# Channel convolutions and sign planes from GpSimd and ScalarE to VectorE, with TensorE's and ScalarE's early work in another order

**Profile.** The page is one execution under the profiler, slowest core; times in us unless marked ns, Lnnn a source line. Parts: engine busy times, 40 slices in busy tenths (PEclk is TensorE's granted clock), DMA queues, the critical chain, the costliest instruction groups (busy, mean ns, idle before and its releaser), DMA issues.

```text
span 187.0 us, 3593 instructions; the slowest of 8 cores (181.9 to 187.0 us)
## 1 busy us (share of the span) xinstructions
PE 148.8 (80%) x1395; PEld 106.3 (57%) x1396; DVE 115.5 (62%) x247; ACT 95.3 (51%) x197; POOL 68.2 (37%) x150
## 2 busy tenths in 40 slices
PE   0006997997789999879999994999999999899320
PEld 0006396443364984348874561986868996478200
DVE  0598999759969379774778328719351367410463
ACT  2784976899999892612205602332286312443101
POOL 3004786989899860678870000000004000000000
PEclk9999996999999999999999997599999996999975
DMA  5899994999960000399999910000000000000000
GB/s 148 239 291 330 235 149 92 237 274 219 152 105 0 4 4 0 86 264 194 263 249 184 323 77 0 4 0 4 0 2 0 4 0 0 4 0 0 0 0 28
DMA packets 5248, 19.45 MB, mean 104 GB/s; under 512 B 720, under 2 KB 1552, under 8 KB 4624
## 3 DMA queue, kind: packets, MB, share of 16 engines
q1 hardware_dynamic: 3504, 14.84, 27.5%
q0 software_dynamic: 1728, 4.39, 15.2%
HBM read 23.49 MB, written 0.13 MB: 126 GB/s over the span
## 4 chain that ended last, share of the span: by engine, by line
PE 58%; DVE 15%; ACT 13%; DMA 9%; issue 3%; SPq 1%; DVEq 0%; ACTq 0%
PE ps L427 15%; PE ps L489 8%; ACT arena L905 7%; DMA arena<-in_w_in 6%; PE ps L849 4%; PE ps L454 4%; DMA arena<-in_w_qr 4%; DVE arena L1256 2%; PE ps L830 2%; PE ps L608 2%; PE ps L688 2%; PE ps L546 2%; PE ps L713 2%; ACT U L905 2%; PE ps L819 2%
## 5 line engine op out<-in xcount | busy, mean ns | idle before, releaser
L908 ACT ACTIVATE arena<-ps 128x512 f32<-128x512 f32 (+3 forms) x33 | 15.3, 523 | 15.8 <-PE ps L694 6.2
L905 ACT ACTIVATE arena<-arena 128x512 f32<-128x512 f32 (+3 forms) x24 | 14.8, 640 | 11.0 <-DVE arena L1253 6.8
L489 PE MATMUL ps<-arena,dmat 128*32 128x384 bf16 (+2 forms) x264 | 14.9, 348 | 1.8 <-DVE arena L1256 1.8
L1673 POOL TENSOR_TENSOR arena<-arena 128x512 f32<-128x512 f32 (+1 forms) x3 | 2.8, 931 | 36.2 <-ACT arena L905 35.9
L454 PE MATMUL ps<-arena,cdiag 128*128 128x512 f32 x32 | 14.4, 595 | 2.0 <-DVE arena L1253 2.0
L1256 DVE TENSOR_SCALAR arena<-rep,consts 128x1536 bf16<-128x1536 bf16 (+2 forms) x21 | 12.9, 648 | 1.7 <-PE ps L489 1.6
L462 PE MATMUL ps<-wst,ones 128*128 128x1 f32 x4 | 0.9, 292 | 15.1 <-ACT arena L905 15.1
L1689 POOL DMA_DIRECT2D rep<-in_idx x12 | 7.0, 593 | 15.6 <-DMA arena<-in_w_out 8.1
L908 ACT ACTIVATE w_lut<-ps 128x460 f32<-128x460 f32 (+2 forms) x10 | 5.2, 525 | 12.2 <-PE ps L489 12.1
L1406 DVE SCALAR_TENSOR_TENSOR arena<-arena,params 128x512 f32<-128x512 f32 x12 | 11.5, 1006 | 0.0
L1673 POOL TENSOR_TENSOR s<-s 128x16 f32<-128x16 f32 (+2 forms) x42 | 10.3, 264 | 2.4 <-DVE s L1467 0.9
(11 more groups left out here) (281 smaller groups left out, 388.7 us busy)
## 6 DMA issues: line engine op xcount, KB each, us to landing
w_o<-in_w_o SPq DMA_DIRECT2D x2, 2048.0 KB, 11.5
arena<-in_w_q SPq DMA_DIRECT2D x1, 2048.0 KB, 23.4
rep<-in_idx POOLq DMA_DIRECT2D x4, 384.0 KB, 22.5
rep<-in_idx POOLq DMA_DIRECT2D x4, 345.0 KB, 10.8
rep<-in_idx POOLq DMA_DIRECT2D x4, 343.0 KB, 9.8
arena<-in_w_in SPq DMA_DIRECT2D x1, 1288.0 KB, 10.4
arena<-in_x SPq DMA_DIRECT2D x2, 512.0 KB, 8.1
U<-in_w_uqT SPq DMA_DIRECT2D x1, 768.0 KB, 13.0
```

The source lines that it names most:

```text
L489: last = mmul(ps[32 * g:32 * g + 32, bank[("w", c)], 0:w], dmat[:, 1 if signs else 0, m, p, :], plane[:, g, :], start=(m == 0 and p == 0), ...
L905: return nc.scalar.activation(out_, in_, func, **kw_)
L908: return nc.scalar.activation(out_, in_, ACT.Copy)
L1673: return g_.tensor_tensor(o, a, b_, op)
```

**Timings so far.**

- median of the runs: 188.4 us (188.28 to 189.27)
- the profiled execution's own time: 188.8 us
- its span on the slowest core: 187.0 us (the other cores 181.9 to 183.7)
- busy share PE, DVE, ACT, POOL: 80%, 62%, 51%, 37%
- chain that ended last, by engine: PE 58%, DVE 15%, ACT 13%, DMA 9%, issue 3%
- mean granted TensorE clock, cores 0 to 7: 0.973, 0.958, 0.953, 0.964, 0.955, 0.958, 0.944, 0.949

**Computes.**

```python
# mixer: x quantised to 8 bits, weights to -1, 0, 1; q = bitlinear(rmsnorm(x), in_proj_w)
z, xBC, dt = split(q)                      # 512, 768 (512 + B 128 + C 128), 8
xBC = silu(causal_conv1d(xBC, conv_w, conv_b))     # 4 taps for each channel
dt = softplus(dt + dt_bias)
h = h * exp(dt * A) + (dt * x) * B         # scan over 256 positions
y = (einsum(h, C) + D * x) * silu(z)
x = layernorm(x + bitlinear(rmsnorm(y), out_proj_w))
x = layernorm(x + cross_attention(x, ctx))         # latent keys and values, rope, window mask
w = lut[idx]                               # a table of 16 values, 688 x 256 indices, three times
x = layernorm(x + (silu(x @ w_gate.T) * (x @ w_up.T)) @ w_down.T)
# second layer: diagonal state space, cross attention, 8-bit float linear
```

**Patch.** GpSimd's two channel convolutions (chunk 3 of the first half, chunk 0 of the second) go: VectorE does three chunks of each half and TensorE two. Sign planes are left to ScalarE for steps 0 to 3 only; steps 4 to 7 are made by VectorE's comparison. TensorE does 52 products of the identity with itself ahead of the first weight sum, the first convolution ahead of the second weight sum, and the input products of the second half in two parts around two convolutions; both G products come ahead of the second half's transposes. On VectorE one scaling of the second half comes ahead of the exponent chain (`sp_ln` to `cum`). ScalarE takes the first evacuation earlier, and the Sign pair of w_out, a weight evacuation and the sines later. The home `q1` now belongs to step index 7 instead of 8. At the entry of the first feed-forward TensorE does four and two weight steps instead of three and one.

```diff
-PE_CONV = ((4, 2), (4, 3))
-DVE_CONV = ((0, 1), (1, 2))
-POOL_CONV = ((3,), (0,))
-SILU_ORDER = ((4, 2, 3, 0, 1), (4, 3, 1, 2, 0))
+PE_CONV = ((4, 2), (4, 2))
+DVE_CONV = ((3, 0, 1), (3, 0, 1))
+SILU_ORDER = ((4, 2, 3, 0, 1), (4, 2, 3, 0, 1))
 DIAGS = (4, 2, 3)
-CHUNKS = ((4, 3, 2, 0, 1), (4, 2, 0, 1, 3))
+CHUNKS = ((4, 3, 2, 0, 1), (4, 2, 3, 0, 1))
...
-SIGN_STEPS = 8
+SIGN_CHUNKS = (0,)
+SIGNED = [i for i in range(WSTEPS) if i // PLANES in SIGN_CHUNKS]
+PLANED = [i for i in range(WSTEPS) if i // PLANES not in SIGN_CHUNKS]
...
-        HOME = (["own", "gate", "U0", "U1", "q0", "down", "own", "gate"] + ["q1", "U0", "U1", "late2", "gate"]
+        HOME = (["own", "gate", "U0", "U1", "q0", "down", "own", "q1"] + ["gate", "U0", "U1", "late2", "own"]
...
             pe.wait_ge(done["consts"], 1)
             pe.wait_ge(done["identb"], 1)
+            keep_warm(52)
             weight_sum(0)
             quantised_in(0)
             pe.wait_ge(done["winq"], 1)
             pe.wait_ge(done["qT"], 1)
-            conv_channels(0)
+            conv_channels(0, CHUNKS[0])
...
+            pe.wait_ge(done["cdiag"], 1)
+            convolve(0, 4)
             weight_sum(1)
...
-            pe.wait_ge(done["cdiag"], 1)
-            convolve(0, 4)
             convolve(0, 2)
...
-            def decays():
+            def masked_decays():
...
-            conv_channels(1)
-            weights(2)
+            conv_channels(1, CHUNKS[1][:2])
+            masked_decays()
+            weights(1)
+            convolve(1, 4)
             decays()
+            convolve(1, 2)
+            conv_channels(1, CHUNKS[1][2:])
...
-            convolve(1, 4)
-            weights(2)
             keys_by_queries(0)
             convolved(0)
-            convolve(1, 3)
+            keys_by_queries(1)
+            weights(3)
...
 
             states_out(0)
-            keys_by_queries(1)
             convolved(1)
             states_out(1)
...
-            weights(3)
-            x_transposed(2, x_b, 0, 1)
+            weights(4)
+            x_transposed(2, x_b, 0, 2)
...
-            sign_pair(le_in[:, :, 0:DI], w_inq[:, :, 0:DI], w_in[:, :, 0:DI], 0)
-            for n in range(2):
...
+            sign_pair(le_in[:, :, 0:DI], w_inq[:, :, 0:DI], w_in[:, :, 0:DI], 0)
+            wql_out(0)
+            evacuated(4)
+            wql_out(1)
...
             fn(qst[:, 4, OWN:OWN + 1], ps[:, bank["own"], S:S + 1], ACT.Copy, scale=0.5).then_inc(done["z_inv"], 1)
-            sign_pair(le_out[:, :, :], w_outq[:, :, :], w_out[:, :, :], 1)
-
...
-            evacuated(4)
-            signs(2)
+            signs(1)
             evacuated(2)
             act.wait_ge(done["sp_floor"], 1)
             fn(row[:, 0, :], rowt[:, 2, :], ACT.Ln).then_inc(done["ln_dt"], 1)
-            signs(3)
+            signs(2)
...
-            convolved(1, SILU_ORDER[1][:1])
-            weights_out(0)
+            sign_pair(le_out[:, :, :], w_outq[:, :, :], w_out[:, :, :], 1)
             by_queries_out(0)
+            convolved(1, SILU_ORDER[1][:2])
             act.wait_ge(done["winq"], 1)
             for i in range(4):
                 tokens_out(i)
-            act.wait_ge(done["s4_rot"], 1)
-            link(fn(s4[:, 7, :], s4[:, 6, :], ACT.Abs))
-            fn(s4[:, 9, :], s4[:, 6, :], ACT.Sin)
-            fn(s4[:, 10, :], s4[:, 7, :], ACT.Sin, scale=-1.0, bias=eps[:, 3:4])
-            signs(2)
-            convolved(1, SILU_ORDER[1][1:])
             by_queries_out(1)
+            signs(1)
+            convolved(1, SILU_ORDER[1][2:])
...
-            signs(1)
+            weights_out(0)
+            act.wait_ge(done["s4_rot"], 1)
+            link(fn(s4[:, 7, :], s4[:, 6, :], ACT.Abs))
+            fn(s4[:, 9, :], s4[:, 6, :], ACT.Sin)
+            fn(s4[:, 10, :], s4[:, 7, :], ACT.Sin, scale=-1.0, bias=eps[:, 3:4])
...
             floored = chain(ts(rowt[:, 1, :], rowt[:, 0, :], par("dt_bias"), ALU.add, 0.0, ALU.max))
             convolve(0, range(1, 2))
+            scaled_in(1, CHUNKS[1][:1])
...
-            scaled_in(1, CHUNKS[1][:2])
+            scaled_in(1, CHUNKS[1][1:2])
             convolve(0, range(2, TAPS))
             scaled_in(1, CHUNKS[1][2:])
...
             convolve(1, range(2, TAPS))
+            score_rows(1)
             dve.wait_ge(done["w_signs"], 2)
             tt(w_outq[:, :, :], w_outq[:, :, :], le_out[:, :, :], ALU.add).then_inc(done["woutq"], 1)
...
-            score_rows(1)
             dve.wait_ge(mm["xtok"], NK)
             v.tensor_copy(xtok[:, NK - 1, :], ps[:, bank[("xtok", NK - 1)], :]).then_inc(done["xtok_last"], 1)
-            planes(2)
+            planes(4)
...
-            planes(2)
+            planes(3)
...
-            planes(2)
+            planes(4)
...
-            planes(5)
+            planes(6)
             residual(2, "o0", x_a)
             ln_apply(2, x_b, xr[:, :])
-            planes(4)
+            planes(2)
...
-            for h in range(2):
-                if h:
-                    pool.wait_ge(done["preC"], 1)
-                    convolve(cvt[:, :, :], cvc[:, :, :], lambda q: prec[:, :, q:q + Q], CC, done["convC"])
-                    replicated(1)
-                    s4_rotation()
-                for c in POOL_CONV[h]:
-                    pool.wait_ge(done["xpre"], chunk_at(h, c))
-                    pool.wait_ge(done["x_ss"], 2)
-                    pool.wait_ge(done["x_q"], 2)
-                    convolve(cv[:, c, h * 512:(h + 1) * 512].rearrange("p (b t) -> p b t", b=2), pool_t.rearrange("p (b t) -> p b t", b=2),
-                             lambda q: xpre[:, c, :, q:q + S], c, done["pool_conv"])
-
+            pool.wait_ge(done["preC"], 1)
+            convolve(cvt[:, :, :], cvc[:, :, :], lambda q: prec[:, :, q:q + Q], CC, done["convC"])
+            replicated(1)
+            s4_rotation()
```

More of the change, by code:

```diff
@@ L307, in decoder @@
         E = sb("E", [P, NH, Q])
-        pool_t = sz[:, :]
         krt = rowt[:, 0:2, :]
@@ L373, in decoder @@
                  "qT", "scB", "xpre", "preC", "convC", "dt", "sp_floor", "sp_ln", "evac", "cum", "conv", "silu", "siluC", "z",
-                 "xtok", "xtok_last", "G", "exp", "M", "pool_conv", "ln_dt", "own", "y2", "y_ss", "y_var", "y_rs", "y_q", "yqT",
+                 "xtok", "xtok_last", "G", "exp", "M", "ln_dt", "own", "y2", "y_ss", "y_var", "y_rs", "y_q", "yqT",
                  "kvc", "krr", "wql", "WVO", "mask0", "sum", "xT", "ql", "rope", "sub0", "exp0", "p0", "p0T", "latT",
@@ L441, in quantised_in, with conv_channels @@
                 last.then_inc(mm["scB"], 1)
-            def conv_channels(h):
-                for c in CHUNKS[h]:
+            def conv_channels(h, cs):
+                for c in cs:
                     k = claim(("xbc", h, c), (done["xpre"], chunk_at(h, c)))
@@ L480, in weights @@
                     bank[("w", c)] = 6 if c >= 2 and c % 2 == 0 else 7
-                    signs = i < SIGN_STEPS
+                    signs = i in SIGNED
                     if signs:
-                        pe.wait_ge(done["sign"], i + 1)
+                        pe.wait_ge(done["sign"], SIGNED.index(i) + 1)
                     else:
-                        pe.wait_ge(done["plane"], i - SIGN_STEPS + 1)
+                        pe.wait_ge(done["plane"], PLANED.index(i) + 1)
                     plane = plane_at(i)
@@ L491, in weights, with keep_warm @@
                     last.then_inc(mm["w"], 1)
+            warmed = []
+            def keep_warm(n):
+                spot = ps[:, 7, (len(warmed) % 4) * P:(len(warmed) % 4 + 1) * P]
+                warmed.append(n)
+                for i in range(n):
+                    mmul(spot, identb[:, :], identb[:, :], start=(i == 0), stop=(i == n - 1))
             pe.wait_ge(done["consts"], 1)
             pe.wait_ge(done["identb"], 1)
+            keep_warm(52)
             weight_sum(0)
@@ L554, in decays @@
                          causalb[:, :].unsqueeze(1).to_broadcast([P, NH, Q]), start=True, stop=False)
+            def decays():
                 pe.wait_ge(done["cum"], 2)
@@ L628, in values_out @@
                     last.then_inc(mm["WVO"], 1)
[L630 to L637, removed]
             weights(4)
@@ L920, in signs @@
             def signs(n):
-                for i in range(len(signed), len(signed) + n):
+                for i in SIGNED[len(signed):len(signed) + n]:
                     signed.append(i)
@@ L928, in signs @@
                         act.wait_ge(mm["wql"], 2)
-                    if HOME[i] == "q0":
-                        act.wait_ge(mm["qT"], 2)
+                    if HOME[i] == "late2":
+                        act.wait_ge(done["woutq"], 1)
                     if slot_before(i) is not None:
@@ L1000, in sign_pair, with wql_out, evacuated @@
                 fn(below, w, ACT.Sign, scale=PAST_HALF, bias=wst[:, 6 + j:7 + j]).then_inc(done["w_signs"], 1)
-            sign_pair(le_in[:, :, 0:DI], w_inq[:, :, 0:DI], w_in[:, :, 0:DI], 0)
-            for n in range(2):
```

(49 more changed lines are left out.)

**After the run.** New time over old: 0.985, so faster.

The changed kernel took 185.94 us (185.55 to 186.76) against 188.77 for the kernel before on the same chip, a ratio of 0.985 [0.981, 0.989]. It is faster by 1.5%, inside the predicted range and 2.3 us above the predicted 183.6. The profiled execution took 185.75 us, with a span of 183.9 us on the slowest core. The other cores took 180.1 to 183.6; before they took 181.9 to 183.7 beside one of 187.0. In these two executions the median core did not gain: 182.75 us before, 182.9 after. In the later runs of both kernels side by side (the last experiment), as the ratio counts them, it gained about 1 us: 181.3 against 182.2.

What follows compares the result with a forecast made beforehand. Up to the first normalisation a relay of engines (ScalarE, TensorE, VectorE) was taken as the bound, with VectorE the limit after the change. Terms 3.4 + 1.0 + 0.4 = 4.8 us, 188.4 to 183.6 us, range 180.3 to 187.2.

Steps and rivals of the forecast that it cites:

- 3.4 us in the first mixer: Up to the first normalisation: VectorE takes y near 65.2 us instead of 68.63, a gain of 3.4 us.
- 1.0 us from the load of w_qr: At the first normalisation: the load, issued earlier, no longer binds in its last stretch, 1 us more.
- 0.4 us at the feed-forward entry: At the feed-forward entry: two more weight steps stand in the pauses, an estimated 0.4 us.
- SiLUs 3.5 us earlier: ScalarE in the first mixer: two sign planes fewer ahead of the exponentials make the SiLUs 3.5 us earlier.
- the last at 59.92 us (59.5 was forecast): VectorE in the first mixer: its last tap of the second half falls near 59.5 us.
- no wait for G: VectorE in the first mixer: the 3.25 us it waited for ScalarE's G count against its 8.1 us of added work.
- put y at 65.2 us: End of the first mixer: with VectorE as the limit, y is taken near 65.2 us instead of 68.63.
- put its issue 8 us earlier: Load of w_qr: it asks for weight step eight, ahead of y's quantisation, so its issue comes some 8 us earlier.
- The early identity products: Start of the kernel: they fit ahead of the first weight sum and give nothing where VectorE is the limit.
- GpSimd's convolutions slow VectorE's taps: VectorE's convolutions: a tap takes 0.69 us, but 1.02 us while GpSimd convolves; 1.3 us from taps at full rate.
- The slower outcome: VectorE becomes the single chain from 30 to 66 us and planes delay y: 191 us; chance of slower 0.06.
- the first taps: VectorE's two added convolution channels: an estimated 0.6 us for each first tap, within 5.3 us for both channels.

Runs made afterwards that it cites:

- the last experiment: The changed kernel run once more, unaltered, beside the one without the early identity products on another chip: 184.21 us, ratio 0.984 to the kernel before.

**Why the prediction came out on the right side and 2.3 us low.**

The kernel was forecast at 183.6 us from 188.4 and measured 185.94 beside 188.77. The forecast summed 3.4 us in the first mixer, 1.0 us from the load of w_qr and 0.4 us at the feed-forward entry. The sum has the right sign, and the time lies in its range, but by luck: the term that carried the forecast, 3.4 us in the mixer, gave no gain that a run shows, and the smallest one, 0.4 us, gave as much as the whole change.

**The main cause is the feed-forward entry.** With four and two weight steps there instead of three and one, and the planes for them ahead of the second residual, the kernel before alone went from 188.75 to 182.54 us, ratio 0.983 [0.974, 0.992]. By the ratio that is 3.2 us, as much as the whole change gives (0.985 [0.981, 0.989]). With the rest of the change and the old entry it took 188.76 us, ratio 1.005 [0.992, 1.018]. The forecast had this term at 0.4 us, from the steps that would fill the pauses. It missed three things, all to be read in the trace before. The third step stood in the pause with its plane not made, so TensorE stopped for 1.8 us there and 0.9 us more before the gate and up products. Behind these stops the 48 products took 5.50 us on two cores and 6.9 to 8.5 on six; with the new entry they take 5.50 on all eight. And two steps fewer stand behind them, 4.9 instead of 5.9 us. For a median core this is 1.2 us ahead of them, 2.05 in them and 1.0 behind.

**The clock is a part of it by itself.** With 28 products of the identity with itself, read by nothing, put into the old pause and nothing moved, the kernel before took 185.20 us beside 188.75, ratio 0.991 [0.986, 0.997], with products of 5.50 us on every core. The granted clock is the number behind the five engines' busy times, on core 5 of the kernel before and then on core 0 of the changed one:

```profile
108.00:114.00 6.00, 3.36 (x54) 1.60 (x53) 4.92 (x12) 1.69 (x5) 0.00 (x0) 0.91 0.00 0
114.00:117.00 3.00, 3.00 (x16) 3.00 (x16) 2.93 (x7) 0.86 (x1) 0.00 (x0) 0.50 0.00 0
117.00:122.00 5.00, 5.00 (x34) 4.90 (x33) 0.63 (x2) 1.32 (x3) 0.00 (x0) 0.72 0.01 3
```

```profile
108.00:114.00 6.00, 6.00 (x54) 4.03 (x54) 1.62 (x4) 1.87 (x5) 0.00 (x0) 1.00 0.52 188
114.00:117.00 3.00, 2.55 (x54) 1.39 (x53) 2.30 (x6) 1.34 (x4) 0.00 (x0) 1.00 0.03 5
117.00:122.00 5.00, 5.00 (x60) 4.44 (x60) 4.83 (x12) 1.91 (x3) 0.00 (x0) 1.00 0.00 0
```

Behind the two stops of the old entry the clock is at 0.50, the 1.2 GHz level, from 114 to 117 us. With the new entry TensorE worked without a stop from 108 to 114, and the clock stays at 1.00, 2.4 GHz. The Trainium skill says in "TensorE: Matmul & The Clock Gate", Part 1, that the default state is throttled and that activity releases it; the trace agrees here, with 0.50 behind the stops and 1.00 without them, while near 153 us the clock fell with TensorE busy (below). The Trainium skill says in the same part that one kernel can meet a different number of slow products from run to run. Here the same program on eight cores met both: 5.50 us on two and up to 8.50 on six. The metric takes the slowest core, so a pause that costs only some cores the clock can still cost the kernel: the slowest core before was one of the six, with 7.95 us.

**The mixer's 3.4 us did not come.** The forecast followed ScalarE and VectorE, and both did what it said: SiLUs 3.5 us earlier, taps of 0.70 us, the last at 59.92 us (59.5 was forecast), no wait for G. The step that failed is the next one: it took VectorE as the limit and put y at 65.2 us. The limit was TensorE. VectorE stood 4.32 us for its transposes and took y at 69.09, 53.3 us after the first weight sum against 53.6 before. Between the first G product and the last product of y TensorE now needs 18.1 us on the slowest core where it needed 15.1 (53.50 to 68.59 before). In those 18.1 us lie a stop of 1.27 us for a PSUM bank, which ScalarE frees behind the Sign pair of w_out that was put in front, and products at half the clock, 1.75 us for the second G and 3.5 us for three weight steps. With this pair behind the first half's tokens and both G the stop was 0.48 us and the second G 0.98, but a stop of 2.88 us for a sign plane took their place: the order is bound at more than one point. How much of the loss belongs to each is not settled. It also varies between executions: the last product of y ended 53.0 us after the first weight sum before (median of the cores), and 53.3 and 51.2 in the two profiles of the changed kernel. Even the best of these is 1.8 us earlier and not 3.4, and that was lost again behind y.

**The load of w_qr no longer binds, but another wait took its place.** The forecast counted 1.0 us for it, and put its issue 8 us earlier. It was issued at 71.2 us on the slowest core instead of 75.5, and nothing waits for it any more; before, six of eight cores waited 0.3 to 1.4 us for it. But TensorE now stops 1.78 us for a plane, ahead of the transposes of the first residual: VectorE makes three planes ahead of this residual, and the fourth that TensorE takes there only behind the normalisation, from 79.26 us. Behind that stop seven of eight cores lose the clock. The products of the first latent projection (`w_dq`) on the slowest core, before and after:

```profile
79.85 0.68 PE L427 MATMUL ps<-xT,w_dq 128*96 128x128 f32 x4
```

```profile
82.28 1.17 PE L427 MATMUL ps<-xT,w_dq 128*96 128x128 f32 x4
```

From 82 to 84 us the granted clock is 0.50 on that core after. From the last product of y to the first latent product the median core took 13.4 us before and 15.6 and 15.7 in the two profiles of the changed kernel, 14.25 on the cores that kept the clock. Up to the first latent product the slowest cores took 67.5 us before and 68.9 after.

**The early identity products do give something.** The forecast said that they give nothing. With them taken out the changed kernel took 186.27 instead of 184.21 us on one chip, and the decay products start up to 2.3 us later, since the first input products run at half the clock: 4.45 instead of 2.33 us. VectorE was busy in that stretch as forecast, but TensorE now has a convolution more in it; that its speed counts for this reason is argued, not tested.

**What the forecast had right besides**: that GpSimd's convolutions slow VectorE's taps, 1.02 us beside them and 0.70 without. The Trainium skill has in "GPSIMD Engine Reference", section 1, "Specifications", that GpSimd shares its interfaces to the data memory with VectorE and contends with instructions of two inputs; the trace agrees. The slower outcome that the forecast named, VectorE as a single chain with 191 us, did not come either, as TensorE and not VectorE was last. One estimate was high: the first taps, put at 0.6 us each, took 1.46/3 = 0.49 us.

**Open.** From the down products to the end five of eight cores took 56.4 instead of 54.8 us in the changed kernel, and one of eight before, by a stretch of half clock near 153 us (0.79 and 0.87 in two windows of 5 us on core 1). The loss sits in four products that take 3.3 to 3.7 us instead of 1.96, and no pause of TensorE explains it: in the 15 us ahead of them its only stop is one of 0.17 us, on the cores that keep the clock too. On core 1 the clock is at 1.00 up to 152 us and at 0.50 from 154 to 156, with TensorE busy all the time. The changed kernel run once more had six such cores, without the early products it had three, and the kernel before with the new entry alone had one. Why the clock falls there, and on which cores, was not tried.

**What to carry to other kernels.**

Where a pause of TensorE is filled with side work, check that the data of that work is ready ahead of the pause, made by the other engine before it enters the chain that causes the pause; a step that must wait for its plane leaves the pause open. Look at the product groups behind each pause on every core, not on one: a group that takes 5.5 us here and 8.5 there has lost the clock, and 28 idle products are a cheap test for it. When work is moved from one engine to another, follow the engine that did not change too; here TensorE, whose list was only put in another order, became the limit.

**What the runs showed of the hardware that wasn't expected.**

Stops of less than two microseconds were enough to lose TensorE's clock on some cores and not on others of the same program: 1.43 and 1.27 us with little work between them, 0.67, 0.49 and 1.78 us from 74 to 80 us (seven of eight cores), or 1.77 and 0.86 us. In the kernel with the old entry and the new mixer the last two left six of eight cores at full clock (5.50 us) and two not (6.91 and 8.28); with the old mixer they left two of eight. With the 1.77 us filled or gone, 48 of 48 cores in six profiles kept it.

The clock also fell without a stop. Near 153 us, behind 15 us in which TensorE stood still once for 0.17 us, four products took 3.3 to 3.7 us instead of 1.96, on five and six of eight cores in the two profiles of the changed kernel and on one in the kernel before, whose products there are the same.
